# Attention block: output weight folded into the values, outcome kept by channels

**Profiler page.** One profiled execution on the slowest core, in us unless ns is written; L12 is line 12 of the kernel. 1 busy time (PEld: TensorE's weight loads), 2 busy tenths in 40 slices (PEclk: granted clock), 3 DMA queues, 4 the chain that ended last, 5 costly groups with the idle time before them and its releaser, 6 DMA issues.

```text
span 186.2 us, 3219 instructions
## 1 busy us (share of the span) xinstructions
PE 175.6 (94%) x1212; PEld 92.1 (49%) x1212; DVE 135.6 (73%) x191; ACT 113.4 (61%) x180; POOL 143.0 (77%) x85
## 2 busy tenths in 40 slices
PE   7989979999798999999999999999999999999992
PEld 7847644444453464536543565346443654444432
DVE  3439876569588986897787778898689765719863
ACT  3658096694986569763887188726972475056600
POOL 4329459996899989999899989998999899980000
PEclk9879999999999999999999999999999999999999
DMA  5920000000000001000100010000100010001002
GB/s 141 284 111 4 0 0 0 5 0 4 0 0 4 1 1 56 5 0 2 60 0 2 2 58 2 0 2 4 56 0 1 4 56 0 5 2 56 0 28 84
DMA packets 3262, 4.84 MB, mean 26 GB/s; under 512 B 704, under 2 KB 1328, under 8 KB 3248
## 3 DMA queue, kind: packets, MB, share of 16 engines
q1 hardware_dynamic: 3248, 4.65, 7.4%
HBM read 2.49 MB, written 2.10 MB: 25 GB/s over the span
## 4 chain that ended last, share of the span: by engine, by line
PE 80%; DVE 10%; POOL 4%; ACT 3%; issue 1%; DVEq 0%; ACTq 0%; POOLq 0%
PE attn L858 28%; PE scores L803 24%; PE wide L781 11%; DVE chunk_max L587 8%; PE scores L881 6%; POOL prob_sum L296 4%; PE misc L875 4%; PE misc L866 2%; PE scores L760 2%; DVE keyed L573 1%; ACT probs L435 1%; PE scores L781 1%; DVE y_out L736 1%; ACT q_hi L370 1%; PE misc L747 1%
## 5 line engine op out<-in xcount | busy, mean ns | idle before, releaser
L296 POOL TENSOR_TENSOR prob_sum<-prob_sum,probs 128x1024 f32<-128x1024 f32 x42 | 99.8, 2376 | 4.2 <-ACT probs L435 0.2
L587 DVE TENSOR_REDUCE chunk_max<-wide 128x1 fp32r<-128x1024 f32 x60 | 73.1, 1218 | 28.5 <-PE wide L781 28.5
L435 ACT ACTIVATE probs<-scores 128x1024 f32<-128x1024 f32 x64 | 63.4, 1023 | 33.6 <-PE scores L803 33.1
L858 PE MATMUL attn<-probs,values 128*64 128x512 f32 x256 | 61.7, 602 | 0.0
L781 PE MATMUL wide<-k_hi,q_hi 64*128 64x512 f32 x120 | 28.6, 473 | 3.4 <-DVE chunk_max L587 3.1
L858 PEld LDWEIGHTS attn<-probs,values 128*64 128x64 f32 x256 | 15.8, 136 | 25.9 <-issue 23.3
L803 PE MATMUL scores<-q_hi,key_hi 64*128 64x512 f32 x128 | 26.6, 411 | 0.9 <-ACT probs L435 0.8
L803 PE MATMUL scores<-q_lo,key_hi 64*128 64x512 f32 x128 | 25.4, 391 | 0.0
L803 PE MATMUL scores<-q_hi,key_lo 64*128 64x512 f32 x128 | 25.3, 390 | 0.0
L781 PEld LDWEIGHTS wide<-k_hi,q_hi 64*128 64x128 f32 x120 | 11.2, 183 | 25.3 <-DVE chunk_max L587 17.8
L296 POOL TENSOR_TENSOR prob_sum<-probs 128x1024 f32<-128x1024 f32 x7 | 16.8, 2401 | 6.4 <-ACT probs L435 6.4
(11 more groups left out here) (117 smaller groups left out, 179.6 us busy)
## 6 DMA issues: line engine op xcount, KB each, us to landing
x_T<-in_x_turned_dram SPq DMA_DIRECT2D x8, 256.0 KB, 4.8
out_dram<-y_out SPq DMA_DIRECT2D x7, 256.0 KB, 2.0
out_dram<-y_out SPq DMA_DIRECT2D x2, 128.0 KB, 1.7
max_rows<-max_T SPq DMA_DIRECT2D x14, 4.0 KB
packed<-in_packed_dram SPq DMA_DIRECT2D x1, 192.0 KB, 3.6
packed<-in_packed_dram SPq DMA_DIRECT2D x1, 130.5 KB, 2.6
bp_all<-in_bp_dram SPq DMA_DIRECT2D x1, 32.0 KB, 3.7
beta_all<-in_beta_dram SPq DMA_DIRECT2D x1, 32.0 KB, 4.2
```

The source lines that it names most:

```text
L296: nc.gpsimd.tensor_tensor(prob_sum[b % 2][:, :], so_far[:, :], probs[i][:, :], ALU.add).then_inc(sum_done, 1)
L435: nc.scalar.activation(probs[i][:, :], scores[flip_of(b, i)][:, :], ACT.Exp, scale=SCALE).then_inc(exp_done, 1)
L587: nc.vector.reduce_max(chunk_max[:, p, j:j + 1], made_in[:, :], AX.X).then_inc(max_done, 1)
L858: product = nc.tensor.matmul(attn[x_half * C:(x_half + 1) * C, :], values[b][:, t * C:(t + 1) * C], probs[i][:, x_half * HALF:(x_half + 1) ...
```

**Old kernel.**

| | before |
|---|---|
| time, median of 3 | 188.01 us (187.05 to 188.15) |
| the profiled execution's own time | 188.03 us |
| its span | 186.2 us |
| busy over the span: TensorE / VectorE / ScalarE / GpSimd | 175.6 / 135.6 / 113.4 / 143.0 us |
| busy from 90 to 110 us (one image): the same four | 19.76 / 16.24 / 13.88 / 18.66 us |
| busy from 150 to 186 us: the same four | 32.20 / 21.66 / 14.54 / 16.18 us |
| subtraction key_lo on GpSimd, at 96.35 us, right behind VectorE's subtraction at 94.86 us | 1.60 us |
| the same at 155.80 us | 1.27 us |
| transpose of 32 x 32 (max_T) on VectorE, mean | 200 ns |

**Reference program.**

```python
xf = group_norm(x, gamma, beta).reshape(B, N, C)      # B=8, N=1024, C=64
q, k, v = xf @ wq + bq, xf @ wk + bk, xf @ wv + bv
attn = softmax(einsum('bnc,bmc->bnm', q, k) * C**-0.5)
out = einsum('bnm,bmc->bnc', attn, v) @ wp + bp
return (xf + out).reshape(B, H, W, C)
```

**Modification.**

- The product wv·wp is applied when the values are made (project_values: a product of the normalised image with w_vp in place of a transpose). project_outcome is gone, and so is the separate residual tile with its bias addition; the normalised image of all eight images is kept (xn), apart from keyed.
- The outcome stays with channels on the partitions: attention is copied to attn_T as before, then multiplied by the inverse denominators, and bias and xn are added. The output is stored in that layout and turned by the host.
- With pixels along the free axis the inverse denominator differs per column and has to be in all 64 partitions of a half: it is transposed on VectorE to rows, stored to DRAM and loaded again with a broadcast (spread_inverse).
- Images 5 and 6 are finished by GpSimd (finish_late). For image 7 the denominators are made in all partitions of a half, and their inverses spread by two transposes on VectorE.
- The slots of several operations in the engines' lists are moved.

```diff
+            def spread_inverse(b):
+                sp.wait_ge(inv_turned, DEN_TILES * (b + 1))
+                sp.dma_start(inverse_rows[b], inv_T[b % 2][0:T, :]).then_inc(inverse_kept, DMA)
+                sp.wait_ge(inverse_kept, DMA * (b + 1))
+                if b >= 2:
+                    sp.wait_ge(y_mul_done, b - 1)
+                for h in range(2):
+                    sp.dma_start(inv_all[b % 2][h * C:(h + 1) * C, :],
+                                 in_half_of_partitions(inverse_rows[b, h * PAIRS:(h + 1) * PAIRS].rearrange("t p -> (t p)"))
+                                 ).then_inc(inverse_spread[b % 2], DMA)
...
+            def finish_late(b):
+                y, n = y_out[b % 2], b - (LAST - 2)
+                pool.wait_ge(attn_copied, b + 1)
+                pool.wait_ge(inverse_spread[b % 2], 2 * DMA * (b // 2 + 1))
+                pool.wait_ge(y_stored[b % 2], DMA * (b // 2))
+                nc.gpsimd.tensor_tensor(y[:, :], attn_T[b % 2][:, :], inv_all[b % 2][:, :], ALU.mult).then_inc(late_mul_done, 1)
+                pool.wait_ge(late_mul_done, n + 1)
+                nc.gpsimd.tensor_tensor(y[:, :], y[:, :], xn[b][:, :], ALU.add).then_inc(late_xn_added, 1)
+                pool.wait_ge(late_xn_added, n + 1)
+                nc.gpsimd.tensor_tensor(y[:, :], y[:, :], bias_out[:, 0:1].to_broadcast([P, HALF]),
+                                        ALU.add).then_inc(late_y_done, 1)
...
+            def turn_inverse(b):
+                dve.wait_ge(inv_done, b + 1)
...
+                for g in range(DEN_TILES):
+                    part = slice(g * SQUARE, (g + 1) * SQUARE)
+                    nc.vector.transpose(inv_T[b % 2][:, part], inv_den[part, b, :]).then_inc(inv_turned, 1)
 
             def divide(b):
-                dve.wait_ge(y_made, b + 1)
-                dve.wait_ge(inv_done, b + 1)
-                nc.vector.tensor_tensor(pixels(misc[:, :]), pixels(misc[:, :]),
-                                        inv_den[:, b, :].unsqueeze(2).to_broadcast([P, T, C]),
+                dve.wait_ge(attn_copied, b + 1)
+                dve.wait_ge(inverse_spread[b % 2], 2 * DMA * (b // 2 + 1))
+                if b >= 2:
+                    dve.wait_ge(y_stored[b % 2], DMA * (b // 2))
+                nc.vector.tensor_tensor(y_out[b % 2][:, :], attn_T[b % 2][:, :], inv_all[b % 2][:, :],
                                         ALU.mult).then_inc(y_mul_done, 1)
 
             def finish(b):
...
-                nc.vector.tensor_tensor(y_out[b % 2][:, :], misc[:, :], residual[b][:, :],
-                                        ALU.add).then_inc(y_done, 1)
+                nc.vector.scalar_tensor_tensor(y_out[b % 2][:, :], y_out[b % 2][:, :], bias_out[:, 0:1], xn[b][:, :],
+                                               ALU.add, ALU.add).then_inc(y_done, 1)
...
-            def turn_values_by_rows(s, to):
+            def project_values_by_rows(s, to):
                 for tt in range(PAIRS):
                     for r in range(2):
                         rows = slice(r * C, (r + 1) * C)
-                        turned = nc.tensor.transpose(to[:, r * HALF + tt * C:r * HALF + (tt + 1) * C],
-                                                     keyed[s % 2][rows, tt * P:(tt + 1) * P], identity[rows, rows])
-                turned.then_inc(turned_made, 1)
+                        product = nc.tensor.matmul(to[:, r * HALF + tt * C:r * HALF + (tt + 1) * C],
+                                                   xn[s][rows, tt * P:(tt + 1) * P], w_vp[rows, rows], start=True, stop=True)
+                product.then_inc(values_made, 1)
...
-            def project_outcome(b):
-                pe.wait_ge(attn_copied, b + 1)
-                for tt in range(PAIRS):
-                    for cols in column_halves():
-                        queries = slice(tt * P + cols.start, tt * P + cols.stop)
-                        product = nc.tensor.matmul(misc[cols, tt * P:(tt + 1) * P], attn_T[b % 2][:, queries],
-                                                   w_vp[:, :], start=True, stop=True)
-                product.then_inc(y_made, 1)
```

The lists of VectorE and GpSimd in the body, and VectorE's end:

```diff
             for b in range(1, LAST):
                 p, s, z = b + 1, b + 2, b + 3
                 reduce_chunk(p, 0, wide)
+                if b >= 2:
+                    turn_inverse(b - 2)
                 reduce_chunk(p, 1, wide)
-                if b >= 2:
-                    divide(b - 2)
-                    finish(b - 2)
...
                 reduce_chunk(p, 3, wide)
+                if b >= 2:
+                    divide(b - 2)
                 reduce_chunk(p, 4, wide)
-                if exists(s):
-                    later_steps(s)
+                turn_denominators(b - 1, misc)
+                if b >= 2:
+                    finish(b - 2)
                 reduce_chunk(p, 5, wide)
-                turn_denominators(b - 1, misc)
                 reduce_chunk(p, 6, wide)
...
                 invert(b - 1)
+                if exists(s):
+                    later_steps(s)
                 reduce_chunk(p, 7, wide)
...
+                if b > 1:
+                    sum_probs(b - 1, T - 3)
+                if exists(p):
+                    split_keys(p)
                 sum_probs(b - 1, T - 2)
+                sum_probs(b - 1, T - 1)
+                sum_probs(b, 1)
                 if exists(s):
                     rstd_of(s)
-                sum_probs(b - 1, T - 1)
-                for i in range(1, T - 2):
+                for i in range(2, T - 3):
                     sum_probs(b, i)
-                    if i == 3:
-                        split_keys(p)
...
+            dve.wait_ge(den_made, BATCH)
+            nc.vector.transpose(last_den_T[:, :], wide[:, 0:HALF]).then_inc(den_turned, 1)
+            dve.wait_ge(den_turned, BATCH)
+            nc.vector.reciprocal(last_inv[:, :], last_den_T[:, 0:HALF:SQUARE]).then_inc(last_inv_done, 1)
...
+            nc.vector.transpose(inv_all[b % 2][:, :].rearrange("p (k i) -> p k i", i=SQUARE),
+                                last_inv[:, :].unsqueeze(2).to_broadcast([P, HALF // SQUARE, SQUARE])
+                                ).then_inc(last_inv_turned, 1)
...
+            for h in range(2):
+                half = slice(h * HALF // 2, (h + 1) * HALF // 2)
+                nc.vector.tensor_tensor(y_out[b % 2][:, half], attn[:, half], inv_all[b % 2][:, half],
+                                        ALU.mult).then_inc(last_mul_done, 1)
+                dve.wait_ge(last_mul_done, h + 1)
+                nc.vector.scalar_tensor_tensor(y_out[b % 2][:, half], y_out[b % 2][:, half], bias_out[:, 0:1],
+                                               xn[b][:, half], ALU.add, ALU.add).then_inc(last_y_done, 1)
```

More of the change, by code:

```diff
@@ L4, with attention_block @@
 from contextlib import ExitStack
-def attention_block(nc, bp, beta, packed_in, x_turned, out):
+def attention_block(nc, packed_in, x_turned, inverse_rows, out, C):
     fp32 = mybir.dt.float32
@@ L12, in attention_block @@
     AX = mybir.AxisListType
-    BATCH, HEIGHT, WIDTH, C = out.shape
-    PIXELS = HEIGHT * WIDTH
-    P = 128
+    BATCH, P, HALF = out.shape
+    PIXELS = 2 * HALF
     T = PIXELS // P
-    HALF = PIXELS // 2
     PAIRS = T // 2
@@ L27, in attention_block, with in_half_of_partitions @@
     DMA = 16
-    COLUMNS = 5
+    COLUMNS = 6
     CONSTS = 2 * P + COLUMNS
-    out_nat = out.rearrange("b h w c -> b (h w) c").rearrange("b (p t) c -> b p (t c)", p=P)
-    def in_all_partitions(v):
-        return v.rearrange("(o c) -> o c", o=1).to_broadcast([P, C])
+    def in_half_of_partitions(row):
+        return row.rearrange("(o q) -> o q", o=1).to_broadcast([C, HALF])
     ctx = ExitStack()
@@ L50, in attention_block @@
         minus_mean_of_group = packed[:, P:2 * P]
-        gamma_col, beta_col, bq_col, bk_col, bv_col = (packed[:, 2 * P + n:2 * P + n + 1] for n in range(COLUMNS))
+        gamma_col, beta_col, bq_col, bk_col, bv_col, bp_col = (packed[:, 2 * P + n:2 * P + n + 1] for n in range(COLUMNS))
         wq_turned = packed[0:C, CONSTS:CONSTS + P]
@@ L65, in attention_block @@
         key_shift = sb("key_shift", [P, 1])
[L66 to L69, removed]
+        bias_out = sb("bias_out", [P, 1])
         x_T = [sb(f"x_T{z}", [P, HALF]) for z in range(BATCH)]
         values = [sb(f"values{z}", [P, T * C]) for z in range(BATCH)]
-        residual = [sb(f"residual{z}", [P, T * C]) for z in range(BATCH)]
+        xn = [sb(f"xn{z}", [P, HALF]) for z in range(BATCH)]
         sum_T = sb("sum_T", [P, BATCH])
@@ L82, in attention_block @@
         chunk_max = sb("chunk_max", [P, BATCH, SQUARE], fp32r)
-        inv_den = sb("inv_den", [P, BATCH, T])
+        inv_den = sb("inv_den", [P, BATCH, SQUARE])
         unused = [sb(f"unused{u}", [P, HALF]) for u in range(2)]
-        keyed = [sb(f"keyed{u}", [P, 2 * HALF]) for u in range(2)]
+        keyed = [sb(f"keyed{u}", [P, HALF]) for u in range(2)]
         q_first = sb("q_first", [P, PIXELS])
@@ L98, in attention_block @@
```

(151 more changed lines are left out.)

195 lines of the change are left out of this document (78 added, 117 removed).

**After the run.** The edit cost 2.6% of the run time.

The kernel after took 195.66 us (median of four, 191.14 to 198.46) against 188.08 us before (187.05 to 190.07); the ratio of the faster executions of each (191.14 and 193.98 us after) is 1.026, interval 1.014 to 1.037. Its span is 189.3 us, 3.1 us more than before.

The account below looks back on a forecast made before the run. TensorE was taken to set the pace, with GpSimd and VectorE close behind. The sum 188.0 - 4.9 - 0.4 + 1.5 was given as 183.2, plus 1.0 for late sums: 184.2 us, range 180.5 to 188.0.

Parts of the forecast that it names:

- The step that failed: VectorE's division and addition on SBUF operands: about 1.8 us each, VectorE some 18.5 us per image, 1.5 us lost over the body.
- the strongest way to the other side: Slow VectorE operations delay chunk maxima about 1 us, twice per image over six images: 12 us, about 191 us; slower, 0.12.
- the late sums: At the end, sums beside GpSimd's new work may cost another 1.0 us.
- TensorE's saving: Output projection's products leave each image (1.09 us), products replacing value transposes cost more: about 0.7 us saved per image, 4.9 over seven.
- the products that replace the transposes: On TensorE, the values' transposes become products of two recorded instructions each, so their 0.40 us of an image doubles.
- The end: Attention copy and two products leave the chain (0.9 us), 0.5 given back for the last inverse's transposes; late sums cost 1.0.

**Why the prediction was wrong.**

- **The main cause.** The kernel is slower because VectorE's division and addition, which read PSUM before (0.70 and 0.69 us), now have both operands in SBUF, and such an operation waits until the operation that GpSimd is running has ended. GpSimd is nearly always running one. They took 1.35 and 1.37 us, and the subtraction of the keys, long before as well (1.80 us), now stands with them in the same stretch at 1.71 us on average. This time lies where TensorE waits for VectorE's maxima, so an image takes 20.92 us against 20.0 before; over the four image periods with divisions the waits cost 8.2 us, and at the end 2.3 us more, which is more than the change saves elsewhere. With one operand of the two operations read from PSUM (so that the output holds other numbers), and nothing else changed, the same kernel took an image in 19.05 us and the profiled execution 181.57 instead of 191.14 us (8.8 us of the difference from the first division on). Conversely the old kernel, with only the addition's operand moved to SBUF, went from 188.0 to 195.8 us; its addition took up to 2.92 us beside GpSimd, and 0.69 us behind GpSimd's last operation. The Trainium skill's page "SBUF — State Buffer" (sections "Who interferes with whom" and "SBUF: two separate sides") describes a port pair of SBUF shared by VectorE and GpSimd as a lock, which a VectorE operation with two SBUF inputs, against a GpSimd operation that reads SBUF, holds or waits for as a whole. The addition in the old kernel that began 0.02 us after a GpSimd sum of 2.39 us, and ended 0.54 us after it, agrees.
- **The step that failed.** The prediction foresaw that the two operations would be slow beside a busy GpSimd, with 1.8 us for each, but took back only 1.5 us for it over the whole body. It had set VectorE's sum of work per image (18.5 us estimated) against the new pace of TensorE (19.3 us) and, finding it smaller, let the waits vanish in the average. VectorE's sum was about right: it was busy for 17.2 to 18.2 us of an image. But from the fourth maximum of an image to the splitting of the queries it has only 0.6 us of idle time in 14.1 us, and TensorE can't run ahead, since the chunks go through one buffer. Against the 19.05 us of the kernel with PSUM operands the waits cost 1.87 us per image, and 8.2 us over four image periods, where the prediction had 1.5. The case that it gave as the strongest way to the other side, waits of the chunk maxima for the slow operations, with a chance of 0.12 for a slower kernel, is the one that happened. That its figure of about 191 us meets the profiled execution is luck: its 12 us of waits were 8.2, and 12 us on top of the savings in its sum (4.9 and 0.4) give 194.7. The sum of the forecast has a slip as well, 188.0 - 4.9 - 0.4 + 1.5 being 184.2 and not 183.2, and 185.2 with the late sums; that 1.0 us doesn't change the outcome.
- **TensorE's saving: the pace right, the terms not.** Expected were 0.7 us per image; the one image of the body without division ran in 19.24 us, 0.75 us less than before, and with PSUM operands it was 0.95 us. But the products that replace the transposes did not double from 0.40 to 0.80 us per image. They took 1.00 us (7.0 us over seven images). With the projection's 1.09 us gone, these rows save 0.49 us per image, not 0.7. Part of the rest of the gain is idle time of TensorE: it was busy for 19.76 of 20.0 us before, and without a gap in the faster periods. What made the remainder was not tried.
- **The start.** Not in the sum at all: GpSimd's first sum of image 1 comes 2.43 us earlier (46.50 against 48.93 us), with two operations less on GpSimd ahead of it and with the slots of TensorE's products moved. Both profiles have one stretch of 4 us with a mean granted clock of 0.57, near the lower of the two levels (1.2 GHz): before from 8 to 12 us, where the first query products took 2.08 us against 1.13 after, and after from 24 to 28 us. Both kernels pay for it, so its place alone does not explain the gain. What does was not tried.
- **The end.** Expected were 0.4 us gained and 1.0 us lost to GpSimd's new work; the stretch from GpSimd's first sum of image 6 to the end became 1.40 us longer. With GpSimd's finishing of images 5 and 6 cut to one column it is 2.28 us shorter than that, that is 0.88 us shorter than before the change. So the loss at the end is the same wait: the last sums on VectorE took 1.63 us beside GpSimd and 1.22 us without. The expected 1.0 us was thus too small; it was 2.3 us.
- **The inverses' way through DRAM.** Left out of the sum, with little harm: with transposes, store and loads of images 0 to 4 gone, an image took 20.86 instead of 20.92 us, and only from image 5 to 6 were 0.66 us saved. What the way costs for images 5 and 6, at the end, was not tried.

**What to carry to other kernels.**

When GpSimd is kept busy, look at where VectorE's operands lie before moving an intermediate from PSUM to SBUF: an operation on two SBUF tensors can pay nearly one whole GpSimd operation (here 2.2 us, beside sums of 2.4 us) on top of its own time; one on a PSUM and an SBUF tensor took the same 0.7 us beside GpSimd throughout. Price such a wait where it falls, in the stretch between two buffers' hand-overs, not in the engine's busy share per period. A period in which the suspected operation happens not to occur (the first, the last) is an experiment that the trace holds already, if one looks at what else differs in it (here the subtraction).

**What the runs showed of the hardware that was not expected.**

- The length of the wait depends on phase: the same subtraction of 128 x 384 elements took from 0.51 to 2.16 us in the kernel after, and an addition of 0.7 us took 2.91 us when GpSimd's sum of 2.39 us had started 0.02 us before it. With GpSimd idle, at the end, that addition took 0.69 us.
- VectorE gets its turn although GpSimd has further sums queued: in the kernel after, the division began at 91.08 and ended at 92.47 us, 0.55 us behind the end of the GpSimd sum that ran from 89.55 us for 2.37 us. So in these traces a VectorE operation waited for one GpSimd operation and not for a queue of them; that shorter GpSimd operations would shorten the wait was not tried.
- GpSimd pays too: a sum that began while the division was still running took 2.64 us instead of 2.37, and four sums in a row took 10.43 us in the kernel after against 10.13 us in the one with PSUM operands.
